# A wait between each mask of VectorE and TensorE's sum of the mask ahead of it

**Trace summary.** The page is one execution under the profiler, slowest core; times in us unless marked ns, Lnnn a source line. Parts: engine busy times, 40 slices in busy tenths (PEclk is TensorE's granted clock), DMA queues, the critical chain, the costliest instruction groups (busy, mean ns, idle before and its releaser), DMA issues. The chain is left out here.

```text
span 4437.2 us, 127022 instructions
## 1 busy us (share of the span) xinstructions
PE 3407.8 (77%) x30897; PEld 2801.7 (63%) x30898; DVE 3298.1 (74%) x11732; ACT 1348.1 (30%) x6580; POOL 2980.9 (67%) x3315
## 2 busy tenths in 40 slices
PE   2577328888758888569996999969998488887886
PEld 2111116666545555469995999969998377776776
DVE  8999614444467777789997999979998767666666
ACT  0000014344334444442223222232222222222664
POOL 3777767777537777457775777757777277775554
PEclk9799757787775555589997999979999655555787
DMA  6111123333312222311112111121112355555332
GB/s 195 48 50 52 50 75 80 79 81 80 51 40 52 53 52 52 46 46 52 51 52 50 51 51 52 52 49 51 52 51 49 86 153 152 152 153 116 100 97 75
DMA packets 310757, 325.21 MB, mean 73 GB/s; under 512 B 112648, under 2 KB 255161, under 8 KB 310554
## 3 DMA queue, kind: packets, MB, share of 16 engines
q0 software_dynamic: 98496, 203.54, 19.1%
q1 hardware_dynamic: 212183, 120.77, 10.0%
HBM read 252.62 MB, written 71.46 MB: 73 GB/s over the span
## 5 line engine op out<-in xcount | busy, mean ns | idle before, releaser
L921 POOL DMA_INDIRECT hop_gbuf<-table,hop_slot x1122 | 1088.1, 970 | 486.0 <-issue 300.4
L921 POOL DMA_INDIRECT layer_gbuf<-table,layer_slot x880 | 837.1, 951 | 367.8 <-issue 197.5
L1128 PE MATMUL PS<-held,hop_nodes 125*128 125x128 bf16 x14850 | 929.1, 220 | 0.5 <-DVE hop_nodes L1321 0.5
L1128 PEld LDWEIGHTS PS<-held,hop_nodes 125*128 125x128 bf16 x14850 | 881.2, 98 | 10.1 <-DVE hop_nodes L1321 1.7
L1383 DVE TENSOR_TENSOR acc<-PS,acc 125x129 f32 (+3 forms) x2640 | 646.4, 285 | 257.8 <-issue 177.3
L921 POOL DMA_INDIRECT scores_gbuf<-tab_kv,scores_slot x440 | 432.4, 983 | 209.6 <-issue 120.8
L354 POOL DMA_INDIRECT dst_rows<-places_rowbuf,places_placebuf x416 | 431.2, 1037 | 190.2 <-issue 130.3
L1009 ACT COPY hop_lt<-PS 96x256 bf16<-96x256 bf16 x660 | 242.8, 368 | 1032.7 <-PE PS L1145 972.2
L1203 PE MATMUL PS<-hop_hm,hop_S 128*125 128x129 f32 x2640 | 450.2, 294 | 69.0 <-DVE acc L1383 63.0
L1203 PE MATMUL PS<-layer_hm,layer_S 128*125 128x130 f32 (+1 forms) x1760 | 435.9, 392 | 56.0 <-DVE acc L1383 43.3
L1321 DVE TENSOR_SCALAR hop_nodes<-lines,node_id 125x384 bf16 (+1 forms) x1650 | 465.9, 336 | 13.0 <-PE PS L1128 8.0
(11 more groups left out here) (383 smaller groups left out, 6529.8 us busy)
## 6 DMA issues: line engine op xcount, KB each, us to landing
edge_v<-scores_gbuf SPq DMA_DIRECT2D x220, 128.0 KB, 2.1
attend_gbuf<-edge_v SPq DMA_DIRECT2D x220, 128.0 KB
hop_gbuf<-table,hop_slot POOLq DMA_INDIRECT x1122
dst_rows<-places_zeros SPq DMA_DIRECT2D x1, 14960.0 KB
layer_rows<-dst_rows SPq DMA_DIRECT2D x220, 68.0 KB
layer_gbuf<-table,layer_slot POOLq DMA_INDIRECT x880
places_rowbuf<-in_edge_attr_dram SPq DMA_DIRECT2D x51, 256.0 KB
scores_gbuf<-tab_kv,scores_slot POOLq DMA_INDIRECT x440
```

The costliest lines, as they stand in the source:

```text
L921: pool.indirect_dma_start(out=gbuf[:, p, k, :], out_offset=None, in_=table, in_offset=bass.IndirectOffsetOnAxis(ap=slot[:, p, k:k + 1], ax ...
L1128: last = nc.tensor.matmul(local_at[:, b * P:(b + 1) * P], nodes[:, p, i, b * P:(b + 1) * P], held3[:, w0 + i, c, :], start=False, stop=(w0 ...
```

**Starting point.**

| what | us |
|---|---|
| median of three runs | 4439.65 |
| profiled execution, its own time | 4438.94 |
| its span in the trace | 4437.2 |
| VectorE busy in the span | 3298.1 (74%) |
| TensorE matmuls busy | 3407.8 (77%) |
| GpSimd busy | 2980.9 (67%) |
| first of the 416 scatters starts | 59.7 |
| last of them starts | 623.5 |
| VectorE's first instruction of the next stage | 632.08 |

**Computes.**

```python
edge_index = jnp.stack([src, dst])
h = jnp.maximum(_layernorm(x, axis=-1), 0.0)
x = x + L0(h, edge_attr_64, ..., edge_index)      # segment_sum(messages, dst)
h = jnp.maximum(_layernorm(x, axis=-1), 0.0)
x = x + L1(h, edge_index, edge_weight, ...)       # segment_sum(msg, dst)
h = jnp.maximum(_layernorm(x, axis=-1), 0.0)
x = x + L2(h, edge_index, edge_type_20, ...)      # three hops
h = jnp.maximum(_layernorm(x, axis=-1), 0.0)
x = x + L3(h, edge_index, ...)                    # attention over the edges
```

**Modification.** TensorE now counts up `ranked` after the sum of each mask, not after the last of a piece. In the second order (k = 1) VectorE waits, ahead of each mask from the second on, until the sum of the mask before it is done. In the first order there is no such wait, and the wait behind each piece counts in masks.

```diff
                         for w in range(NW):
                             pe.wait_ge(masked, n * NW + w + 1)
-                            last = nc.tensor.matmul(acc_place[:, j], ident[:, :], piece(cum, j)[:, w, :], start=(w == 0), stop=(w == NW - 1))
-                        last.then_inc(ranked, 1)
+                            nc.tensor.matmul(acc_place[:, j], ident[:, :], piece(cum, j)[:, w, :], start=(w == 0),
+                                             stop=(w == NW - 1)).then_inc(ranked, 1)
...
                             for w in range(NW):
                                 at = piece(cum, j)[:, w, :]
+                                if k == 1 and w >= 1:
+                                    dve.wait_ge(ranked, len(PIECES[0]) * NW + w)
                                 last = v.scalar_tensor_tensor(out=at, in0=at, scalar=off[:, w:w + 1], in1=piece(onehot_all, j)[:, w, :],
                                                               op0=ALU.add, op1=ALU.mult).then_inc(masked, 1)
-                            dve.wait_ge(ranked, k * len(PIECES[0]) + n + 1)
+                            dve.wait_ge(ranked, (k * len(PIECES[0]) + n + 1) * NW)
```

**Predicted.** Two chains, GpSimd's scatters ending the first stage and VectorE's, were taken to matter; VectorE 36 us late at half clock less 17.5 hidden gives 18.5 us, 1 to 3 at full clock. It predicted 4456 us, range 4436 to 4463.

**Outcome.** Slower: a run takes 0.59% more time than it did.

The changed kernel takes 4464.84 us (median of five runs, 4462.99 to 4468.79) against 4439.65 us (4435.41 to 4446.34): the ratio is 1.0059, 95% interval 1.0047 to 1.0071. It is 25.2 us slower. The forecast was 4456 us in a range up to 4463: the right side, too small a step. The profiled execution of the changed kernel took 4468.79 us and spans 4467.1 us.

A forecast was written before the change was run, and what follows sets the result against it.

The forecast's parts named there:

- the right side: Whole kernel: slower by over 0.2%, given a chance of 0.55, against 0.37 within 0.2% and 0.08 faster.
- the masks and sums turn serial: Second order of the first stage: mask and sum alternate over 25 rounds, 39 or 57 us instead of 21.
- the clock stays low: TensorE, pausing in each round, was expected to stay at low clock for most of the second order's masks.
- a round at half clock takes 2.3 us: Second order: mask 0.57, two passes of 0.71 and some 0.3 us handing over twice; about 1.55 us at full clock.
- some 17.5 us of lateness are hidden: ScalarE's root ends at 503.66, next batch is wanted at 521.67; about 17.5 us of VectorE's lateness hidden.
- the forecast's own sum at half clock: First stage's end: 36 us of VectorE lateness less 17.5 hidden moves it by 18.5 us.
- the freed scatter's gain is lost at the root: Gaps between masks free the GpSimd scatter, worth some 10 us, but lateness beyond 17.5 us stops the scatters anyway.
- the other side: Clock rises after a few rounds, lateness about 19 us nearly all hidden, 4441 us; within 0.2% had chance 0.37.
- the 1 to 3 it gave: First stage's end: predicted to move by 1 to 3 us if TensorE runs at full clock.

**Why the prediction had the side right and the size wrong.**

The main cause of the measured 25.2 us: with the wait, mask and sum alternate in 25 rounds of 2.50 to 2.54 us at TensorE's half clock, 63.2 us where the overlapped run took 21.0. That makes VectorE's variance some 42 us later. ScalarE's square root waits for it between chunks 20 and 21 of the scatters that end the stage, and GpSimd, without staged rows, stands still for 40.45 us.

**That the masks and sums turn serial, and that the clock stays low: right.** The forecast had the clock low for most of the masks; the granted clock was 0.50 through all of them, where TensorE paused for 0.74 to 0.79 us in each round. With three matmuls of zeros put into each pause, and nothing else altered, the clock rose to 1.00 within about 7 us of the first mask, a round fell to 1.73 us, and the masks and sums took 45.1 us. So 18.2 of the 42.2 us of lateness go with the clock. At the last scatter, counted from the first mask, these are 17.7 of 24.6 us, and 6.9 remain with the serial order.

**That a round at half clock takes 2.3 us: this is the step that failed.** The forecast added a mask of 0.57 us, two passes of 0.71 and 0.3 us for handing over, there and back. The 0.57 and the 0.71 are spacings in an unbroken run: there a mask starts every 0.57 us though each lasts 0.64, so the end of one lies under the start of the next. Alone, a mask takes 0.65 to 0.70 us, and a sum 1.76 from the start of its first pass to the end of its second, where two spacings are 1.42; the two handings over are under 0.1 us together. (The profile models the ends of matmuls, so a sum with its handings over, 1.84 us, is surer than its parts.) Against the forecast the mask costs 0.12 us more and the sum with its handings over 0.12 more. The difference of 0.23 us between 2.53 and 2.3, 25 times, is 6 us; VectorE's run became 63.2 us and not 57, its lateness 42.2 and not 36.

**That some 17.5 us of lateness are hidden: right, in part by luck.** Two terms that the forecast had left out or under-priced nearly cancel. The measured figure is 18.0. The rows still had to be staged behind the root, 1.32 us from its end to the scatter (545.80 to 547.12), where the forecast took only some 0.5 us off. But before the change the root began 1.35 us behind the variance (503.44 against 502.09), because ScalarE loaded a table for 1.28 us in between; the changed kernel loads it at 487.64, long before, and its root begins 0.03 us behind the variance. The 42.2 us of lateness less 18.0 are 24.2, beside 24.1 at the first scatter of chunk 21 when counted from the first mask, and 25.2 timed.

**The size of the step.** The forecast of 4456 us is a step of 16.4 us, 8.8 too small: 6.2 by the round, and 2.2 because 4456 lies below the forecast's own sum at half clock, 4439.65 + 18.5 = 4458.15. With the round put right and nothing else, that sum would have been 4439.65 + 42.2 - 17.5 = 4464.4 us, beside 4464.84 measured; that it comes so close is in part luck, as the runs spread over 5.8 us.

**That the freed scatter's gain is lost at the root: right.** The scatter that lasted 10.94 us under the masks now takes 0.97. With the root moved behind three more chunks, VectorE just as late, the kernel came out at 0.9985 of the kernel before (0.9975 to 0.9994) and the last scatter 10.2 us earlier; the same move without the change gave 1.0001 (0.9991 to 1.001). The gain was there all along, behind a gate that the lateness shut.

**That on the other side the time would stay at 4441 us if the clock rose: somewhat too good.** With the clock raised by the matmuls of zeros the ratio was 1.0021 (1.0012 to 1.0031), a loss of 5.3 to 13.8 us. The rounds at the full clock took 1.73 us and not 1.55, as the mask and the sum were priced by their spacing here too, and the first three took 2.50, 2.50 and 2.01; the lateness was 24.1 us and not 19. (By the forecast's own terms a lateness of 18 to 19 us less 17.5 is 0.5 to 1.5 us, and not the 1 to 3 it gave.)

The Trainium skill, "SBUF — State Buffer", section "Who interferes with whom", says that VectorE and GpSimd share one pair of ports, that a VectorE instruction with two SBUF inputs contends with a GpSimd instruction that reads SBUF, and that the order of issue decides which of the two blocks. The traces agree that such instructions meet, but not on how long one is held. The masks read two tensors from SBUF, one float32 and one bfloat16, and a scatter stood still for about 10 us under them, through many masks of 0.64 us; under the cumulative sum of 21.82 us, which reads one tensor from SBUF and one from PSUM, each scatter took 0.97. But the normalisation of the kernel before subtracts the mean and squares in ten instructions of some 0.75 us back to back (490.79 to 498.36), whose two inputs also lie in SBUF, and the scatters that start under them took 1.17 to 1.59 us, so none was held for more than the length of one:

```profile
490.79 3.77 DVE L620 TENSOR_TENSOR aux<-X,stat 125x640 f32<-125x640 f32 x5
...
491.59 1.59 POOL L354 DMA_INDIRECT dst_rows<-places_rowbuf,places_placebuf  x1 [0.30 <-issue]
```

That the pauses between the masks free the scatters is shown. Why a row of masks holds one off to its end and these instructions do not, and whether the ports are the reason, no run here shows.

**What to carry to other kernels.**

A pause that lets another engine in should be no longer than that engine needs: with two masks in flight instead of one, pauses of 0.30 to 0.36 us freed the scatters nearly as well as the long ones (the last scatter 9.9 us earlier), and the kernel became faster (0.9981, 0.9972 to 0.9991) instead of slower. When a wait makes two engines alternate, price a round from instructions that stand alone, not from their spacing in a back-to-back run (here 2.53 us and not 2.3), and add the clock that TensorE has with that pause in each round. Before slowing an engine off the critical path, look for the place where the path waits for it later, and read there how much lateness fits.

**What had not been expected of the hardware.**

One GpSimd scatter can be held off through many VectorE instructions, not only through one: it stood 10.94 us under masks that start every 0.57 us, starting at 150.38 and ending 0.84 us behind the last mask, though the two scatters ahead of it, under the first masks of the row, took only 1.27 and 1.39 us. Not every row of VectorE instructions does it: under ten of the normalisation the longest scatter took 1.59 us. Pauses of 0.30 to 0.36 us behind every second mask brought the longest scatter down to 1.33 us.

TensorE's clock stayed at 0.50 for 63 us although TensorE was busy for 1.75 of each 2.53 us; with the pauses cut to 0.19 to 0.25 us by the added matmuls it stood at 1.00.
